# The first two sequences' q/k convolution as products on TensorE, with a new start and a new order

## The chip, the cores and the metric

The kernel runs as one launch on the 8 cores of a Trainium2 chip. Every core has its own TensorE (matrix products, "PE" in the profile, with "PEld" for its weight loads), VectorE ("DVE"), ScalarE ("ACT"), GpSimd ("POOL") and SyncE ("SP", which only starts transfers here), and 16 DMA engines. The cores do not talk to each other. The metric is the device time of the slowest core in microseconds; lower is better.

## What is computed

A decoder of two layers on 32 sequences of 128 tokens and 128 features; each core has four sequences. Six stages follow each other, each with a layer norm ahead and a residual behind:

```python
for stage in (window_attention, context_attention, routed_ffn,      # layer 0
              delta_net, biased_context_attention, quantised_ffn):  # layer 1
    x = x + stage(layernorm(x))
```

The change bears on the fourth, a gated delta rule with a causal convolution of four taps ahead of it. In the reference:

```python
mixed = hidden_states @ W_qkv.T                    # 512 q, 512 k, 1024 v channels
y = conv over the last 4 tokens, per channel       # conv_w: 4 taps for each channel
mixed = silu(y)
z = hidden_states @ W_z.T
beta = sigmoid(hidden_states @ W_b.T)
g = -exp(A_log) * softplus(hidden_states @ W_a.T + dt_bias)
q, k, v = split(mixed)                             # 8 key heads, 16 value heads of 64
S = S * exp(g_t);  delta = (v_t - S k_t) * b_t;  S = S + k_t delta^T;  o_t = S q_t
out = (rmsnorm(o * silu(z)) * norm_weight) @ W_out.T
```

## The kernel before

A core's sequences are b = 0 to 3. Sequence b belongs to lane b mod 2 (two lanes with buffers of their own) and turn b // 2 + 1. Each stage is written as steps per engine; a step is a few instructions for one sequence, it waits on semaphores and raises one at its end. In which order an engine does the steps of all stages and sequences is written out in a table, PLAN: for each step, one number per sequence (0, 1, 2, 3), and the engine does its steps in rising order of these numbers. Steps without a sequence ("extras", such as preparing weights) stand in the same table with one number each. An engine's queue is strictly in order: a step that waits holds up all that stand behind it. The plan interleaves the stages, so that sequence 0 is in the context stage while sequence 3 is still in the window stage; in the delta stage both sequences of turn 1 are worked through, and then those of turn 2.

Loads. All inputs are loaded once, by `T.load` (L69) and `T.issue` (L75 to L80). SP issues them in one order (L2343): x_in0 (two sequences of x), attn_in (four window weights of 64 KB), x_in1 (the other two), context_in, routed_in, quant_in, delta_in, biased_in, quantised_in. ACT issues ident_in and consts_in (headmask, identb, window). Each group has one semaphore, and who needs any of it waits for all of it. delta_in (L1214 to L1225) ends with the projection weights for q and k (wqk, 512 KB), those for v (raw, 512 KB), and four broadcasts: row k of the taps of the v channels, 4 KB, to all 128 partitions of wv[:, k, :].

Start. DVE takes the row moments of the four sequences as x lands (L2376 to L2381, `row_moments` L401), and POOL the roots (L2368 to L2371), all ahead of the first step of the plan. The plan starts with the window stage: `xnT_ps` (L449), `qkv_ps` (L454 to L456), `scores` (mask product L467, masked scores L470), `x_new` (L616).

Weights for the delta stage. `scale_weights_pool` (L1249 to L1254): eight steps on POOL, each multiplies 512 columns of wv by those of raw in place, so that the convolution of v becomes four accumulating products (`project_v` L1395). `turn_taps_dve` (L1260) turns the taps of the q and k channels, `decay_constants_dve` (L1266), `scale_out_act` (L1256) and these all wait for delta_in. In the plan of before, DVE comes to delta_in at `turn_taps_dve`, between the fourth sequence's window `pT_dve.3` and the second sequence's context `second_variance` (L795, with the root on POOL at L783, then `both_deviations` L803); POOL comes to it at the first scaling, ahead of the second sequence's `second_root`.

Opening of the delta stage. `normalise` (L1633), `turn_x` (L1339), `project_gates` (L1335), then `project_qk` (L1341 to L1354): for k and then q, four products of 128x128 in f32 (each is two TensorE instructions). `newest_tap` (ACT, L1519) multiplies the projection by the newest tap, `older_tap` (DVE, L1643) adds the three older ones, four instructions each, and `silu_qk` (L1527) follows. Meanwhile `gate_step_dve` (L1284 to L1301) computes g and beta in 24 small steps for both sequences of a turn, POOL spreads g (`g_rows` L1602), TensorE sums it up (`gram` L1366, L1367), ACT takes the exponent (`exp_gram` L1533), POOL weighs by beta (`weigh` L1610), and with the products of the keys (`key_products` L1380) DVE makes n (`make_n` L1655) and p (`make_p` L1664). Then come `spread_rows` (L1388), `project_v` (L1395) and the solves.

## Time and profile before

| | us |
|---|---|
| median of 3 runs | 421.52 (421.52 to 421.66) |
| the profiled execution | 422.04 |
| its span on the slowest core (core 5) | 420.2 |
| spans of cores 0 to 7 | 415.6, 412.3, 419.8, 415.0, 411.6, 420.2, 407.9, 419.4 |
| PE, DVE, ACT, POOL busy on core 5 | 369.0 (88%), 284.8 (68%), 209.8 (50%), 80.9 (19%) |
| moved by the core's DMA queues | 12.42 MB |

A span runs from a core's first instruction to its last; the time is some 1.8 us longer than the longest span. The profiled core's rows count from that core's own first instruction. PEclk is the granted clock of TensorE as a share of 2.4 GHz; in the first microseconds it reads 1.00 where the record has no entry yet, and there the durations of equal products tell the level. A row of the timeline gives the start, the busy time, engine, line, operation, output<-inputs and, in brackets, how long the engine idled before it and what ended that. DMA share is the mean busy share of a core's 16 DMA engines.

### The profile page before, as it was taken

What the parts mean: (1) busy time and instruction counts of PE and PEld (TensorE: products, weight loads), DVE (VectorE), ACT (ScalarE), POOL (GpSimd) and SP (SyncE); (2) the same over time, 40 slices, a digit from 0 to 9 for tenths busy, and PEclk for the clock granted to TensorE, in tenths of its full rate; (3) what the DMA queues carried; (4) which work ended last, traced back from release to release, by engine and by line L of the source; (5) the groups of instructions that cost most, each with busy time, mean ns of one, the idle gap of its engine ahead of it and who ended that gap; (6) DMA issues with size and microseconds to landing.
All of it is one profiled execution on the core that took longest, in us unless ns stands there. A gap on an engine that the chain in (4) does not pass through costs nothing.

```text
span 420.2 us, 12066 instructions; the slowest of 8 cores (407.9 to 420.2 us)
## 1 busy us (share of the span) xinstructions
PE 369.0 (88%) x5140; PEld 280.6 (67%) x5140; DVE 284.8 (68%) x854; ACT 209.8 (50%) x482; POOL 80.9 (19%) x88
## 2 busy tenths in 40 slices
PE   0899998998999971779977989889889999999996
PEld 0523677997888771334545988774647788778996
DVE  4464878868675769889644256698773657877376
ACT  0221876958856364372122335654604355577671
POOL 2000028302340010860001630512200300410000
PEclk9999999879999966697995979969989999999999
DMA  6994900000000000000000000000000000000000
GB/s 167 272 286 123 237 4 2 2 0 2 1 2 2 1 0 0 3 0 2 2 5 6 3 3 2 2 0 2 5 2 3 5 5 2 2 2 0 2 2 26
DMA packets 11970, 12.42 MB, mean 30 GB/s; under 512 B 4182, under 2 KB 9734, under 8 KB 11916
## 3 DMA queue, kind: packets, MB, share of 16 engines
q1 hardware_dynamic: 11340, 11.42, 9.8%
q8 instruction: 40, 0.66, 0.6%
q10 hardware_dynamic: 576, 0.23, 0.3%
q14 instruction: 14, 0.11, 0.1%
HBM read 11.37 MB, written 0.27 MB: 28 GB/s over the span
## 4 chain that ended last, share of the span: by engine, by line
PE 78%; DVE 10%; ACT 6%; issue 3%; DMA 1%; POOL 1%; SPq 1%; DVEq 0%; POOLq 0%; ACTq 0%
PE ps L1395 7%; PE ps L1451 6%; PE ps L934 6%; PE ps L470 4%; PE ps L1367 3%; PE ps L2191 3%; PE ps L2181 3%; PE ps L1434 3%; PE ps L1487 2%; PE ps L486 2%; DVE s_qk L1643 2%; PE ps L1419 2%; PE ps L1463 2%; PE ps L724 2%; PE ps L1899 2%
## 5 line engine op out<-in xcount | busy, mean ns | idle before, releaser
L414 POOL TENSOR_TENSOR rstd<-spread,minus_half 128x1 f32<-128x1 f32 x20 | 11.6, 580 | 157.2 <-DVE spread L406 157.1
L1395 PE MATMUL ps<-s_wv,s_xnT 128*128 128x512 f32 x64 | 30.9, 633 | 0.0
L1602 POOL TENSOR_TENSOR s_gd<-s_upto,s_gl 128x512 f32<-128x512 f32 x16 | 16.2, 1043 | 58.1 <-DVE s_gl L1284 41.7
L1643 DVE SCALAR_TENSOR_TENSOR s_qk<-ps,s_taps,s_qk 128x127 f32<-128x127 f32 (+2 forms) x96 | 26.3, 340 | 1.5 <-ACT s_qk L1519 0.7
L1618 POOL TENSOR_TENSOR s_norm<-s_norm,minus_half 128x8 f32<-128x8 f32 x8 | 13.9, 1735 | 58.1 <-DVE s_norm L1781 58.1
L1395 PEld LDWEIGHTS ps<-s_wv,s_xnT 128*128 128x128 f32 x64 | 13.3, 208 | 17.5 <-issue 17.4
L1434 PE MATMUL ps<-s_tc,s_qb 32*32 32x32 f32 x1280 | 19.8, 198 | 5.2 <-issue 4.1
L1434 PEld LDWEIGHTS ps<-s_tc,s_qb 32*32 32x32 f32 x1280 | 16.7, 109 | 11.0 <-issue 8.6
L1419 PEld LDWEIGHTS ps<-s_xc,s_n 32*32 32x32 f32 x1280 | 15.6, 109 | 8.6 <-issue 4.5
L1610 POOL TENSOR_TENSOR s_gd<-s_gd,s_beta 128x512 f32<-128x512 f32 x16 | 16.3, 1039 | 24.0 <-ACT s_gd L1533 24.0
L1419 PE MATMUL ps<-s_xc,s_n 32*32 32x32 f32 x1280 | 17.7, 198 | 2.9 <-DVE s_xc L1722 1.6
L1550 ACT ACTIVATE s_v<-ps 128x512 f32<-128x512 f32 (+1 forms) x16 | 9.4, 594 | 18.3 <-PE ps L1395 12.9
L1367 PE MATMUL ps<-s_gd,s_after 128*128 128x512 f32 x32 | 18.1, 651 | 0.0
L2181 PE MATMUL ps<-s_hT,s_w 128*128 128x128 f32 x128 | 16.4, 276 | 0.0
L1575 ACT ACTIVATE s_qb<-ps 32x256 f32<-32x256 f32 x16 | 6.0, 376 | 20.7 <-PE ps L1419 20.6
L1541 ACT ACTIVATE s_nc<-s_n 32x256 f32<-32x256 f32 x32 | 13.3, 414 | 5.0 <-DVE s_n L1655 4.6
L1550 ACT ACTIVATE s_y<-ps 128x512 f32<-128x512 f32 x16 | 9.5, 600 | 12.3 <-PE ps L1463 7.1
L470 PE MATMUL ps<-s_kq,s_qT 32*128 32x512 f32 x32 | 15.7, 1074 | 0.0
L1451 PEld LDWEIGHTS ps<-s_y,s_pt 128*128 128x128 f32 x128 | 14.9, 192 | 1.1 <-issue 1.0
L2181 PEld LDWEIGHTS ps<-s_hT,s_w 128*128 128x128 f32 x128 | 15.4, 192 | 0.4 <-ACT s_hid L2221 0.4
L2191 PE MATMUL ps<-s_w,s_hid 128*128 128x128 f32 x128 | 15.5, 276 | 0.0
L1451 PE MATMUL ps<-s_y,s_pt 128*128 128x128 f32 (+1 forms) x128 | 15.3, 275 | 0.0
(300 smaller groups left out, 978.0 us busy)
## 6 DMA issues: line engine op xcount, KB each, us to landing
s_wv<-in_L_attn_conv SPq DMA_DIRECT2D x4, 512.0 KB
s_n<-in_L_ffn_expert_w SPq DMA_DIRECT2D x1, 1024.0 KB, 6.5
s_wkv<-in_L_xattn_Wkv SPq DMA_DIRECT2D x1, 512.0 KB, 5.5
s_w<-in_L_ffn_w1T SPq DMA_DIRECT2D x1, 512.0 KB
s_w<-in_L_ffn_w2T SPq DMA_DIRECT2D x1, 512.0 KB
s_w<-in_L_ffn_w3T SPq DMA_DIRECT2D x1, 512.0 KB
s_wz<-in_L_attn_WzT SPq DMA_DIRECT2D x1, 512.0 KB
s_wout<-in_L_attn_WoutT SPq DMA_DIRECT2D x1, 512.0 KB
```

What stands on the lines that cost most here:

```text
L470: mm = nc.tensor.matmul(bank(b, k), qT[b][rows, :], kq[b][rows, :, :].rearrange("p a b -> p (a b)"), start=False, stop=True)
L934: mm = nc.tensor.matmul(bank(b, h, 128 * e, 128 * e + 128), lhs(4 * h + e), rhs(4 * h + e), start=(add is None), stop=(add is None or e == 3))
L1367: nc.tensor.matmul(bank, after[:, :], gd[l][:, 4 * c:4 * c + 4, :].rearrange("p h n -> p (h n)"), start=False, stop=True).then_inc(g["gram ...
L1395: mm = nc.tensor.matmul(low(l, h), xnT[sequence(l, turn)][:, k:k + 128], wv[:, k, 512 * h:512 * h + 512], start=(k == 0), stop=(k == TAPS ...
L1419: mm = nc.tensor.matmul(high(l, h, 32 * i, 32 * i + 32)[q + right:q + right + 32, :], n_[l][q:q + 32, EACH * h + i, q + right:q + right + ...
L1434: mm = nc.tensor.matmul(high(l, h, 256 + 32 * i, 288 + 32 * i)[to, :], qb[l][from_, EACH * h + i, :], tc[l][from_, EACH * h + i, :], start ...
L1451: mm = nc.tensor.matmul(bank(l, h, some.start, some.stop)[outs, :], lhsT(l, EACH * h + i), flat_of(rhs[l], h)[rows, some], start=True, sto ...
L1550: nc.scalar.activation(out[l][first_row:128, EACH * h:EACH * h + EACH, :], bank(l, h)[first_row:128, :], func).then_inc(g[signals_it][l], 1)
L1610: nc.gpsimd.tensor_tensor(gd[l][:, 4 * c:4 * c + 4, :], gd[l][:, 4 * c:4 * c + 4, :], beta[:, sequence(l, turn), 4 * c:4 * c + 4].unsqueez ...
L1643: mm = nc.vector.scalar_tensor_tensor(out=qk[l][:, c, age:], in0=ps[l][:, 128 * c:128 * c + 128 - age], scalar=taps[:, TAPS - 1 - age, c:c ...
L2181: mm = nc.tensor.matmul(bank(b, k % 2, 128 * r, 128 * r + 128), w1[:, 4 * k + r, :], hT[b][:, :], start=True, stop=True)
L2191: mm = nc.tensor.matmul(bank(b, h, 128 * (e % 4), 128 * (e % 4) + 128), hid[b][:, 2 * e + c, :], w2[:, 2 * e + c, :], start=(c == 0), stop ...
```

## The change

- Transfers: attn_in goes from SP's queue to ACT's, between ident_in and consts_in; x_in1 follows x_in0 on SP.
- The first moments and first roots become steps of the plan.
- TensorE makes 14 bf16 products of 128x512 on a tile of ones before it waits for ident_in, and ACT makes one Exp before its first step (so that its table is loaded).
- A new tile wqk4 (2 MB) is filled by four more broadcasts of 512 KB, the taps of the q and k channels, in delta_in ahead of the four for wv. POOL multiplies it by wqk: `scale_weights_pool` has 16 steps now.
- In turn 1 (sequences 0 and 1) `project_qk` makes four accumulating products per 128 channels, on x shifted by the tap's age; `silu_qk` reads PSUM; `newest_tap` and `older_tap` do nothing. Turn 2 is as before.
- PLAN has new numbers throughout. DVE comes to delta_in at `decay_constants_dve`, now behind the fourth sequence's window `stats` and the third sequence's context `sub.0`; `turn_taps_dve` stands later. ACT's `scale_out_act` stands behind the second sequence's context `q`. POOL's order around it is: the second sequence's window `rstd` and `second_root`, three scalings, the fourth's window `rstd`, seven scalings, the fourth's `second_root`, one scaling; then three scalings ahead of the routed stage's first `xs`, and two between two `rstd` of the routed stage.

```diff
@@ window_attention
+    def first_moments(b):
+        def step(dve):
+            dve.wait_ge(*T.x_in[b // LANES])
+            row_moments(nc, T, dve, T.shared["norm"][b % LANES], NORM_STEPS * (b // LANES), b)
+        return step
+    def first_root(b):
+        def step(pool):
...
@@ delta_net
-    wqk, wv = sb("wqk", [128, 1024]), sb("wv", [128, TAPS, 1024])
+    wqk, wqk4, wv = sb("wqk", [128, 1024]), sb("wqk4", [128, TAPS, 1024]), sb("wv", [128, TAPS, 1024])
...
     loads += [(wqk[:, :], A["L1_attn_WqkvT"][:, 0:1024]), (raw[:, :], A["L1_attn_WqkvT"][:, 1024:2048])]
+    loads += [(wqk4[:, k, :], A["L1_attn_conv"][k:k + 1, 0:1024].to_broadcast([128, 1024])) for k in range(TAPS)]
     loads += [(wv[:, k, :], A["L1_attn_conv"][k:k + 1, 1024:2048].to_broadcast([128, 1024])) for k in range(TAPS)]
-    W_STEPS = 2 * TAPS + 1 + 1
+    W_STEPS = 4 * TAPS + 1 + 1
...
     def scale_weights_pool(k, c):
             pool.wait_ge(w_in, w_all)
-            columns = slice(512 * c, 512 * c + 512)
-            nc.gpsimd.tensor_tensor(wv[:, k, columns], wv[:, k, columns], raw[:, columns], ALU.mult).then_inc(w_step, 1)
+            columns = slice(512 * (c % 2), 512 * (c % 2) + 512)
+            w, plain = (wqk4, wqk) if c < 2 else (wv, raw)
+            nc.gpsimd.tensor_tensor(w[:, k, columns], w[:, k, columns], plain[:, columns], ALU.mult).then_inc(w_step, 1)
...
                 for c in range(4 * half, 4 * half + 4):
-                    mm = nc.tensor.matmul(ps[l][:, 128 * c:128 * c + 128], wqk[:, 128 * c:128 * c + 128],
-                                          xnT[b][:, TAPS - 1:], start=True, stop=True)
+                    if turn == 1:
+                        for k in range(TAPS):
+                            mm = nc.tensor.matmul(ps[l][:, 128 * c:128 * c + 128], wqk4[:, k, 128 * c:128 * c + 128],
+                                                  xnT[b][:, k:k + 128], start=(k == 0), stop=(k == TAPS - 1))
+                    else:
+                        mm = nc.tensor.matmul(ps[l][:, 128 * c:128 * c + 128], wqk[:, 128 * c:128 * c + 128],
+                                              xnT[b][:, TAPS - 1:], start=True, stop=True)
...
         def silu_qk(half):
+                if turn == 1:
+                    act.wait_ge(g["qk_ps"][l], at["qk_ps"] + done(turn, 1 - half))
+                    nc.scalar.activation(some, low(l, half), ACT.Silu).then_inc(g["qk"][l], 1)
...
         def older_tap(half, age):
             def step(l, turn):
+                if turn == 1:
+                    return
...
@@ decoder
-            T.issue(nc.sync, "x_in0 attn_in x_in1 context_in routed_in quant_in delta_in biased_in quantised_in")
+            T.issue(nc.sync, "x_in0 x_in1 context_in routed_in quant_in delta_in biased_in quantised_in")
...
+            pe.wait_ge(T.constants_set, 2)
+            for _ in range(WARM_UP):
+                nc.tensor.matmul(T.bank(B - 1, 1), T.ones1[:, :], T.ones1[:, :].unsqueeze(1).to_broadcast([128, 4, 128]), start=True, stop=True)
             pe.wait_ge(*ident_in)
...
-            T.issue(nc.scalar, "ident_in consts_in")
+            T.issue(nc.scalar, "ident_in attn_in consts_in")
+            act.wait_ge(T.constants_set, 1)
+            nc.scalar.activation(T.warm[:, :], T.minus_half[:, :], ACT.Exp)
```

## Rows read from the trace of the kernel before

**Rows 1.** Spans of the cores, with the mean granted clock of TensorE.

```profile
core 0: 415.6 us, clock 0.914
core 1: 412.3 us, clock 0.934
...
core 5: 420.2 us, clock 0.923
```

**Rows 2.** Masked scores of the window stage, cores 0 and 5: ns min/median/max, first and last start.

```profile
L470 PE MATMUL ps<-s_kq,s_qT x32: 587/640/974, 15.6 to 38.3; 32*128 32x512 f32 x32
...
L470 PE MATMUL ps<-s_kq,s_qT x32: 587/1056/1217, 15.4 to 50.2; 32*128 32x512 f32 x32
```

**Rows 3.** Timeline of POOL around delta_in's landing: core 0 (three rows), core 1, core 5.

```profile
58.66 1.26 POOL L1253 TENSOR_TENSOR s_wv<-s_wv,s_wv_raw 128x512 f32<-128x512 f32 x1 [5.51 <-DMA s_wv<-in_L_attn_conv]
...
60.72 7.41 POOL L1253 TENSOR_TENSOR s_wv<-s_wv,s_wv_raw 128x512 f32<-128x512 f32 x6
...
71.88 0.55 POOL L783 TENSOR_TENSOR s_second<-s_second,minus_half 128x1 f32<-128x1 f32 x1 [2.15 <-DVE s_second L798]
...
61.33 1.26 POOL L1253 TENSOR_TENSOR s_wv<-s_wv,s_wv_raw 128x512 f32<-128x512 f32 x1 [4.53 <-DMA s_wv<-in_L_attn_conv]
...
65.00 1.28 POOL L1253 TENSOR_TENSOR s_wv<-s_wv,s_wv_raw 128x512 f32<-128x512 f32 x1
```

**Rows 4.** Timeline of VectorE on core 0 at the same place.

```profile
58.62 0.85 DVE L1263 STREAM_TRANSPOSE s_taps<-s_tap_rows 32x32 f32<-32x32 f32 x4 [5.49 <-DMA s_wv<-in_L_attn_conv]
...
62.01 1.22 DVE L803 TENSOR_TENSOR rstd<-rstd,s_second 128x1 f32<-128x1 f32 x1
```

**Rows 5.** Windows on cores 0, 1, 4: busy per engine, then PEclk, DMA share, GB/s.

```profile
44.00:60.00 16.00, 12.72 (x126) 10.06 (x122) 7.89 (x30) 9.77 (x41) 2.92 (x4) 1.00 0.89 129
...
44.00:60.00 16.00, 15.21 (x187) 11.64 (x185) 10.16 (x34) 12.73 (x52) 2.75 (x5) 1.00 0.88 168
...
48.00:56.00 8.00, 8.00 (x92) 6.33 (x91) 3.77 (x15) 6.49 (x31) 1.92 (x4) 1.00 0.98 318
```

**Rows 6.** Timeline of SP on core 5: one of the four window weights.

```profile
1.65 0.42 SPq L80 DMA_DIRECT2D s_wq<-in_L_attn_Wq  x1
```

**Rows 7.** One line on core 0: ns min/median/max, first and last start.

```profile
L803 DVE TENSOR_TENSOR rstd<-rstd,s_second x4: 150/156/1215, 44.3 to 76.0; 128x1 f32<-128x1 f32 x4
```

**Rows 8.** Timeline of core 5 from the delta stage's opening to the first n.

```profile
150.17 0.60 DVE L1633 TENSOR_SCALAR s_xn<-x,moments,rstd 128x128 f32<-128x128 f32 x2 [1.46 <-ACT s_w L1048]
...
152.40 3.75 PE L1351 MATMUL ps<-s_xnT,s_wqk 128*128 128x128 f32 x16
...
161.06 3.17 DVE L1643 SCALAR_TENSOR_TENSOR s_qk<-ps,s_taps,s_qk 128x127 f32<-128x127 f32 x12
...
168.34 5.09 POOL L1602 TENSOR_TENSOR s_gd<-s_upto,s_gl 128x512 f32<-128x512 f32 x5 [16.33 <-DVE s_beta L1284]
...
170.43 0.61 PE L1366 MATMUL ps<-s_causal,identb 128*128 128x512 bf16 x1 [9.55 <-POOL s_gd L1602]
...
170.83 1.91 PE L1367 MATMUL ps<-s_gd,s_after 128*128 128x512 f32 x2
...
176.01 2.04 POOL L1610 TENSOR_TENSOR s_gd<-s_gd,s_beta 128x512 f32<-128x512 f32 x2 [0.59 <-ACT s_gd L1533]
...
178.46 1.28 DVE L1655 TENSOR_TENSOR s_n<-ps,s_gd 128x512 f32<-128x512 f32 x2
```

**Rows 9.** Windows of core 5 in that stretch, columns as in group 5.

```profile
151.00:158.00 7.00, 6.91 (x33) 6.56 (x33) 4.67 (x21) 5.04 (x16) 0.55 (x1) 0.52 0.00 0
158.00:161.00 3.00, 1.58 (x12) 1.24 (x11) 2.86 (x14) 2.10 (x9) 0.00 (x0) 1.00 0.00 0
161.00:171.00 10.00, 0.57 (x2) 0.48 (x3) 9.90 (x44) 3.54 (x7) 2.66 (x3) 0.50 0.01 2
```

**Rows 10.** Chain of waits, core 5, at the projection of v: start, us, what.

```profile
191.46 8.80 PE ps L1395 x16
...
202.56 6.87 PE ps L1395 x16
```

More of the change, by code:

```diff
@@ L1524, in step @@
             def step(l, turn):
-                act.wait_ge(g["conv"][l], at["conv"] + 3 * done(turn, 1 - half))
                 some = qk[l][:, 4 * half:4 * half + 4, :]
-                nc.scalar.activation(some, some, ACT.Silu).then_inc(g["qk"][l], 1)
+                if turn == 1:
+                    act.wait_ge(g["qk_ps"][l], at["qk_ps"] + done(turn, 1 - half))
+                    nc.scalar.activation(some, low(l, half), ACT.Silu).then_inc(g["qk"][l], 1)
+                else:
+                    act.wait_ge(g["conv"][l], taps_added(5 - 3 * half))
+                    nc.scalar.activation(some, some, ACT.Silu).then_inc(g["qk"][l], 1)
             return step
@@ L2320, in decoder @@
         T.minus_half = T.keep("minus_half", [128, 16])
-        T.iota8 = T.keep("iota8", [128, 8])
+        T.iota8, T.warm = T.keep("iota8", [128, 8]), T.keep("warm", [128, 16])
         T.ident, T.identb = T.keep("ident", [128, 128]), T.keep("identb", [128, 128], BF16)
@@ L2330, in decoder @@
         T.banks = lambda b: T.ps[b % LANES][:, 1024 * (b // LANES):1024 * (b // LANES) + 1024]
-        x_in = [T.load(f"x_in{k}", [(T.x[:, b, :], A["x"][b]) for b in range(LANES * k, LANES * k + LANES)]) for k in range(TURNS)]
+        T.x_in = [T.load(f"x_in{k}", [(T.x[:, b, :], A["x"][b]) for b in range(LANES * k, LANES * k + LANES)]) for k in range(TURNS)]
         ident_in = T.load("ident_in", [(T.ident[:, :], A["ident"])])
@@ L2378, in _ @@
                 nc.vector.memset(ones, 1.0).then_inc(T.constants_set, 1)
-            for b in range(B):
-                dve.wait_ge(*x_in[b // LANES])
-                row_moments(nc, T, dve, norm[b % LANES], NORM_STEPS * (b // LANES), b)
             run(dve, "vector", stages)
```

114 lines of the change are left out of this document (62 added, 52 removed), and 287 rows, old and new, of the table PLAN.

## The prediction

> **What bounds the kernel now.** First the spans of the cores: the time is the slowest core's, and cores 0, 1 and 5 need 415.6, 412.3 and 420.2 us for the same work [rows 1]. That asks for a line that differs between two cores. The masked scores of the window stage do: a product takes 640 ns on core 0 and 1056 on core 5, at the maximum 1217 [rows 2]. That is the 1.2 GHz level against the 2.4 GHz one. Core 5 stays at the lower level for most of this stage; by the table of spans above, cores 2 and 7 are as long as it, and I count them with it.
>
> The warm cores do not keep what they win. On cores 0 and 1 POOL's first scaling of the value weights starts at 58.66 and 61.33, after 5.51 and 4.53 us of idling for the last transfer of delta_in [rows 3]. VectorE waits for the same semaphore at turn_taps_dve, 5.49 us on core 0 [rows 4], and most of the context stage stands behind it in VectorE's order. Core 5 gets there at 65.00 without a wait [rows 3]. So two limits lie side by side: the clock on the cold cores, the landing of delta_in on the others. From the first scaling to the end of the span it is 356.9 us on core 0 (415.6 - 58.66), 351.0 on core 1 and 355.2 on core 5.
>
> What lands last are four broadcasts of 512 KB, one row of taps sent to 128 partitions each. While they run, from 44 to 60 us, core 0's DMA engines are busy for 0.89 of the time and move only 129 GB/s, core 1's 168; core 4's move 318 from 48 to 56 [rows 5]. They are limited by the reading, not by when they are issued.
>
> **The change part by part.**
>
> *Four more broadcasts, 2 MB (2097 KB).* They stand in delta_in ahead of the four for the value weights, so the one semaphore comes later by what they take. At core 0's 129 GB/s that is 16.2 us, at core 4's 318 it is 6.6, at core 1's 168 it is 12.5 [rows 5]. I take core 1's, the later to land of the two slow ones: 61.3 + 12.5 = 73.8. No core of before sent eight broadcasts while seven others did so too, so both ends stay in the range.
>
> *Four window weights from SP's queue to ACT's.* Each held SP for 0.42 us, 1.7 in all [rows 6]. So delta_in may be issued up to 1.7 us earlier; or nothing comes of it, because the broadcasts run at the pace of the reading. I take 1.0. Here the Trainium skill speaks against a gain: "DMA: Bandwidth & Descriptors" (Issuing engines are not separate DMA queues) says that transfers started on several engines share the same 16 DMA engines and that only issue time is saved. The busy DMA engines agree; by that rule alone the sum below would be 1.0 higher. On ACT's queue the four put headmask, identb and window back by about 1.7 us; they are needed by the scores and the mask product ahead of them, the first at 15.4 [rows 2], and the projections before it hide that; without that cover it is the 1.7 us.
>
> *x first, moments as steps, table load and fourteen products ahead.* Their aim can be read from the rows: x_in1's place behind the weights, and cold scores. A cold bf16 product of 512 columns takes 0.61 us [rows 8], fourteen 8.5. Whether they lift the clock on cores 2, 5 and 7 no row shows; if so those cores gain up to their lag (65.00 against core 0's arrival at 58.66 - 5.51 = 53.15, some 12 us). But whatever a core wins ahead of the landing it now spends waiting: with the landing at 72.8 even core 5 of before (65.00 [rows 3]) would wait 7.8 us. I cost the whole start at nothing, gain or loss: the cover is the wait itself, and a loss of up to 7.8 us stays hidden too. If the cover is gone (a cheap landing) the start decides again, in the first rival.
>
> *What is queued behind the new wait.* VectorE now waits at decay_constants_dve, behind the third sequence's context sub.0; some 17 of its context steps have moved ahead of the wait. ACT waits at scale_out_act, later than these. POOL waits at its first scaling, now behind the second sequence's second_root; after it come two more scalings, the last window root, seven scalings, and then the last sequence's second_root. At 1.235 us each (7.41 for six [rows 3]) this is 10 x 1.24 + 0.55 = 13.0 us from landing to that root, against 71.88 - 58.66 = 13.2 before [rows 3]. I take -0.2: this chain is not shortened by the new order. The rest of the span behind the first scaling was 356.9 on core 0 and 351.0 on core 1, which landed later, 354.0 in the mean; with a still later landing more is out of the way, so I take 353.0.
>
> *Eight more scalings on POOL.* 8 x 1.24 = 9.9 us; ten lie in the 13.0 us above, and the last five stand among the routed steps, where POOL has little to do; cost nothing, and 5 x 1.24 = 6.2 us at delta's entrance if that cover goes. Beside the scalings one VectorE instruction, both_deviations, took 1.22 us where its median is 0.16 [rows 4, 7]. The Trainium skill's "SBUF — State Buffer" (SBUF: two separate sides) has a rule for it that speaks against the change: a VectorE instruction with two SBUF inputs and a GpSimd one exclude each other for their whole length. By it each added scaling can hold VectorE back once; 1.06 us per seven scalings here would make 1.2 for eight, and the sum 1.2 higher.
>
> *The delta opening.* Before, on core 5, TensorE projects from 152.40, VectorE then adds 48 older taps (0.264 each, 3.17 for twelve) among the gate steps, POOL gets the first gates at 168.34 after 16.33 us of idling, and TensorE starts the grams at 170.43 after 9.55 us, 20.3 us after normalise at 150.17 [rows 8]. After: 64 products of two instructions each in place of 16. A cold instruction takes 0.234 (3.75 for 16), a warm one an estimated half of it, 0.117. The clock was at its lower level (0.52) from 151 to 158 and at the full one in the next 3 us [rows 9]; so 5.3 us cold do 23 of the 128 instructions, and 105 warm ones take 12.3: the projections end 2.2 + 5.3 + 12.3 = 19.8 after normalise, with the small products of the gates about 20.5. The grams begin no earlier than before. What is won comes behind: gates ready 8 us earlier, VectorE free, and TensorE warm at the grams, before which the clock had fallen while TensorE waited (0.50 from 161 to 171 [rows 9]). From 20.5 on I estimate for two grams 1.3 (half of the 2.5 that gram.0 took cold: 0.61 for its first product and 1.91 for its next two [rows 8]), two weighings 2.0 on POOL, an exp of as many columns taken as one weighing, 1.0, and 1.3 for n.0 itself [rows 8]: 26.1 for the first n where it was 29.6 (178.46 + 1.28 - 150.17): 3.5 us. project_v ran 8.80 on the first lane and 6.87 on the second [rows 10]; if TensorE arrives warm, 1.9 more. I take 3.5 + 0.9 = 4.4, with 2.0 and 5.4 as ends (the lower one leaves the grams at half pace). Turn 2 is unchanged and moves along.
>
> **The sum**, for a core like 0 or 1: landing 73.8 - 1.0, then 353.0 - 0.2 - 4.4, is a span of 421.2. The profiled execution took 422.04 at a span of 420.2, so 1.8 lies around it: 423.0. The median of the runs was 0.5 lower, at 421.52: **422.5 us**, +0.2%.
>
> **The rivals.**
> 1. *The broadcasts are cheap* (core 4's price 6.6 [rows 5]): landing 67.9, 5.9 less, 416.6. For it: core 4's rates. Against: cores 0 and 1 stayed at 129 and 168. The start's work then shows. Chance 0.20.
> 2. *The taps on VectorE were the whole limit of the opening*: 48 x 0.264 = 12.7 us go, TensorE's added time takes 2.7 back, 10.0 instead of 4.4: 416.9 (411.0 with rival 1). For it: VectorE busy 9.90 of 10 us [rows 9]. Against: the grams' start, above. Chance 0.10.
> 3. *Slower: the broadcasts saturate.* Eight cores reading two rows of 4 KB 128 times at core 0's 129 GB/s: landing 61.3 + 16.2 = 77.5, no issue gain (+1.0), the rest 354.0, opening gain 2.0: 73.8 becomes 77.5, in all 3.7 + 1.0 + 1.0 + 2.4 = 8.1, 430.6. The time passes that of before from a landing of 72.8 on, counted as in the sum. For it: DMA engines as full at 129 GB/s as at 318. Chance 0.18.
> 4. *Slower: TensorE becomes the bound.* If the opening stays cold, 128 x 0.234 = 30.0 against the 17.6 above: 12.4 later, 434.9. Against: the rise at 158, with TensorE busy 6.91 of the 7 us before [rows 9]. Chance 0.05.
> 5. *The warm-up does not do what it says* and cores 2, 5 and 7 stay cold: they come to the landing at 65, before it; the others set the time: 422.5 again. Chance 0.05.
>
> **How the numbers follow.** The forecast holds 0.42, with 418.5 to 426.5 as its own range. The range over all, 411.5 to 430.5, takes in rivals 1, 2 and nearly all of 3; it leaves out both cheap cases together and rival 4. A difference within 0.2% (420.7 to 422.4) is about what a measurement of this kernel can tell from none. Faster: 0.18 of rival 1, 0.09 of 2, 0.11 of the forecast: 0.38. Same: 0.02 + 0.01 + 0.09, and 0.02 of rival 5: 0.14. Slower: 0.22 of the forecast, 0.18, 0.05 and 0.03: 0.48.
>
> **What would show it.** POOL's first scaling at 70 to 76 us on all cores, with an idle time of 10 us or more that a DMA ends, and the same at decay_constants_dve, would confirm the landing; at 62 to 68, rival 1. Window scores at 640 ns on cores 2, 5 and 7 would confirm the warm-up; then spans of all cores should lie within some 5 us. In the opening, the first gram about 20 us after normalise and n three us earlier. The prediction is wrong if POOL does not wait for delta_in: then the time falls by the whole difference of the landing.

## The result and the profile after

The changed kernel is **slower**. Its profiled execution took 434.56 us at a span of 432.7 (before: 422.04 at 420.2), another 432.75. The ratio to the kernel before, in alternating runs on one chip, is 1.0284 [1.0231, 1.0337]. Executions in which one die ran at a lower granted clock than the other, or that took over 1.5% longer than the fastest of their kernel, are left out of every ratio and every time below (the profiles of e12, e13 and e14 are of such executions); where too few remain there is no ratio, and stretches are read instead. I had forecast 422.5, with 411.5 to 430.5 as range.

The table of spans of the changed kernel answers to [rows 1].

```profile
core 0: 418.9 us, clock 0.927
core 1: 432.2 us, clock 0.889
core 2: 420.7 us, clock 0.931
core 3: 426.9 us, clock 0.916
core 4: 432.7 us, clock 0.893
```

Cores 5 and 7 lie with 0 and 2, core 6 with 3. Cores 1 and 4 set the time. Masked scores of the window stage, core 0 and then core 4, in the form of [rows 2]:

```profile
L489 PE MATMUL ps<-s_kq,s_qT x32: 587/640/692, 16.7 to 40.5; 32*128 32x512 f32 x32
...
L489 PE MATMUL ps<-s_kq,s_qT x32: 587/1056/1217, 17.7 to 50.6; 32*128 32x512 f32 x32
```

Core 4 stays at the lower clock, as core 5 did before, and the first product starts 1 to 2 us later than in [rows 2], not earlier. The reason stands in core 4's timeline of the start:

```profile
1.09 5.57 PE L2398 MATMUL ps<-ones 128*128 128x512 bf16 x14 [1.09 <-DVE ones L2419]
...
4.07 0.98 ACTq L81 DMA_DIRECT2D window<-in_window  x1
...
12.60 0.60 DVE L589 TENSOR_SCALAR s_xn<-x,moments,rstd 128x128 f32<-128x128 f32 x2 [5.42 <-DMA window<-in_window]
...
13.09 0.66 PE L468 MATMUL ps<-ident,s_xn 128*128 128x128 f32 x2 [6.43 <-DVE s_xn L589]
```

The fourteen products run, then TensorE idles 6.43 us. That idling does not set the cold cores apart: cold core 1 idles 5.97 us, warm core 2 7.30. VectorE's very first window step waits for the whole group consts_in, whose last member (window) now lands at 12.57 (4.07 + 8.50, row of the chain below). The landing of delta_in shows on POOL, cores 0, 3 and 4, as in [rows 3]:

```profile
65.80 1.28 POOL L1277 TENSOR_TENSOR s_wqk<-s_wqk 128x512 f32<-128x512 f32 x1 [6.72 <-DMA s_wv<-in_L_attn_conv]
...
78.74 0.55 POOL L803 TENSOR_TENSOR s_second<-s_second,minus_half 128x1 f32<-128x1 f32 x1
...
64.78 1.27 POOL L1277 TENSOR_TENSOR s_wqk<-s_wqk 128x512 f32<-128x512 f32 x1 [4.75 <-DMA s_wv<-in_L_attn_conv]
...
69.14 1.27 POOL L1277 TENSOR_TENSOR s_wqk<-s_wqk 128x512 f32<-128x512 f32 x1
...
76.73 0.55 POOL L420 TENSOR_TENSOR rstd<-spread,minus_half 128x1 f32<-128x1 f32 x1 [3.87 <-DVE spread L412]
...
85.98 0.55 POOL L803 TENSOR_TENSOR s_second<-s_second,minus_half 128x1 f32<-128x1 f32 x1
```

Six cores wait for the transfer (4.75 to 9.88 us) and start at 64.8 to 69.5. Cores 1 and 4, the cold ones, arrive at 68.5 and 69.1 and do not wait. VectorE on core 0, at the place of [rows 4]:

```profile
65.06 0.88 DVE L2174 SCALAR_TENSOR_TENSOR s_n<-s_w,s_half,s_n 128x128 f32<-128x128 f32 x3
...
66.47 0.64 DVE L1292 TENSOR_SCALAR s_endless<-s_decay 128x16 f32<-128x16 f32 x1
67.14 1.19 DVE L1294 TENSOR_SCALAR s_decay<-s_decay 128x16 f32<-128x16 f32 x1
...
70.08 1.22 DVE L815 SCALAR_TENSOR_TENSOR s_second<-moments,rstd 128x1 f32<-128x1 f32 x1 [0.31 <-POOL rstd L420]
...
71.79 3.42 DVE L2174 SCALAR_TENSOR_TENSOR s_n<-s_w,s_half,s_n 128x128 f32<-128x128 f32 x3
```

On core 0, VectorE does not wait for delta_in at L1292 at all (core 6 alone waits there, 2.4 us). But three products of the same shape take 0.88 before POOL multiplies and 3.42 while it does. Windows of core 0 (columns as in [rows 5]) show what follows on TensorE; the last row is the first product behind its long idle time, from core 0's timeline:

```profile
48.00:56.00 8.00, 7.63 (x83) 6.47 (x83) 6.54 (x23) 6.47 (x24) 2.20 (x4) 1.00 0.93 208
...
70.00:75.00 5.00, 0.99 (x5) 0.43 (x4) 4.89 (x6) 4.63 (x13) 5.00 (x5) 0.92 0.01 2
75.00:80.00 5.00, 3.76 (x18) 3.76 (x19) 3.79 (x10) 1.77 (x6) 5.00 (x6) 0.50 0.01 3
80.00:85.00 5.00, 5.00 (x26) 5.00 (x25) 3.88 (x13) 2.12 (x6) 0.53 (x1) 0.50 0.00 0
...
90.00:95.00 5.00, 5.00 (x32) 4.86 (x31) 1.09 (x3) 1.56 (x5) 0.00 (x0) 0.50 0.00 0
...
76.24 3.67 PE L744 MATMUL ps<-s_v,s_pT 77*128 77x65 f32 x16 [4.22 <-DVE s_pT L859]
```

TensorE gets 0.99 us of work in 70 to 75, waits for VectorE, and then runs at half clock until beyond 90. The chain of waits of core 4 (start, us, what) has the same places:

```profile
4.07 8.50 DMA window<-in_window
...
81.56 3.33 DVE s_n L2174 x3
85.93 3.68 PE ps L744 x16
```

The opening of the delta stage, core 0, at the places of [rows 8], and a window for [rows 9]:

```profile
153.74 0.60 DVE L1671 TENSOR_SCALAR s_xn<-x,moments,rstd 128x128 f32<-128x128 f32 x2 [1.29 <-ACT s_w L1068]
...
155.75 9.01 PE L1377 MATMUL ps<-s_xnT,s_wqk 128*128 128x128 f32 x64 [0.15 <-ACT s_ba L1540]
...
162.76 8.03 POOL L1640 TENSOR_TENSOR s_gd<-s_upto,s_gl 128x512 f32<-128x512 f32 x8 [7.18 <-DVE s_gl L1308]
...
168.75 3.82 PE L1377 MATMUL ps<-s_xnT,s_wqk 128*128 128x128 f32 x32
...
175.86 2.04 POOL L1648 TENSOR_TENSOR s_gd<-s_gd,s_beta 128x512 f32<-128x512 f32 x2 [5.07 <-ACT s_gd L1571]
...
177.93 0.69 DVE L1695 TENSOR_TENSOR s_n<-ps,s_gd 128x512 f32<-128x512 f32 x1 [0.20 <-POOL s_gd L1648]
```

```profile
165.00:172.00 7.00, 7.00 (x65) 7.00 (x65) 1.65 (x3) 2.00 (x7) 5.79 (x6) 1.00 0.00 0
```

The projections end 18.8 us after normalise begins (168.75 + 3.82 - 153.74), and both instructions of n.0 are done at 24.9 (177.93 + 0.69 - 153.74) where it was 29.6 before. TensorE is at the full clock.

**Where the 12.5 us are.** I cut each span at steps that every kernel here has: the last of the window stage's 16 mask products begins (two are missing in the record of some cores); the last residual of the context stage; the last of the routed stage; the end. Slowest core before (5) against slowest core after (4), in us:

| | before | after | difference |
|---|---|---|---|
| to the last mask product | 49.3 | 49.7 | +0.4 |
| from there to the context stage's end | 56.5 | 72.1 | +15.6 |
| routed stage | 42.9 | 42.0 | -0.9 |
| delta stage and all behind it | 271.5 | 268.9 | -2.6 |
| span | 420.2 | 432.7 | +12.5 |

The two ends of the largest term, core 5 before and then core 4 after (mask products, last residual of the context stage), and windows of the stretch between them:

```profile
L467 PE MATMUL ps<-window,identb x16: 379/634/634, 14.4 to 49.3; 128*128 128x512 bf16 x16
L859 DVE TENSOR_TENSOR x<-x,ps x4: 277/278/284, 94.7 to 105.5; 128x128 f32<-128x128 f32 x4
49.30:105.80 56.50, 53.29 (x477) 45.84 (x476) 45.57 (x158) 43.52 (x134) 17.81 (x21) 0.91 0.06 14
...
L486 PE MATMUL ps<-window,identb x16: 379/607/634, 16.7 to 49.7; 128*128 128x512 bf16 x16
L879 DVE TENSOR_TENSOR x<-x,ps x4: 287/288/288, 105.8 to 121.5; 128x128 f32<-128x128 f32 x4
49.70:121.80 72.10, 61.21 (x480) 52.51 (x479) 51.27 (x158) 43.80 (x136) 25.45 (x27) 0.81 0.26 54
```

The mean granted clock of the stretch falls from 0.91 to 0.81, for nearly the same number of products (477 and 480). At full clock but for a half-clock part, that is some 10 us at half clock before and 27 after (2 x 0.09 x 56.5 and 2 x 0.19 x 72.1); half of the difference, an estimate of 8 to 9 us, is what the clock takes of the 15.6.

### The profile page after: what moved, and what is told of

Its sections match the earlier page's. It is cut to its first block, busy times and chain, and to the rows that moved or that the text cites. A ratio compares the mean times of both kernels' runs of the same rounds, so it can differ in the third digit from the quotient of the medians.

```text
span 432.7 us, 12227 instructions; the slowest of 8 cores (418.7 to 432.7 us)
## 1 busy us (share of the span) xinstructions
PE 384.3 (89%) x5250; PEld 295.2 (68%) x5250; DVE 278.7 (64%) x806; ACT 206.0 (48%) x467; POOL 91.9 (21%) x96
## 4 chain that ended last, share of the span: by engine, by line
PE 71%; DVE 13%; ACT 7%; issue 3%; POOL 3%; DMA 2%; ACTq 1%; DVEq 0%
PE ps L1483 6%; PE ps L954 6%; PE ps L1427 5%; PE ps L1377 4%; PE ps L2221 3%; PE ps L489 3%; PE ps L2231 3%; PE ps L1466 3%; PE ps L1451 3%; PE ps L744 2%; PE ps L1495 2%; PE ps L1399 2%; DMA window<-in_window 2%; PE ps L505 2%; POOL s_norm L1656 1%
## 5 line engine op out<-in xcount | busy, mean ns | idle before, releaser
L1451 PEld LDWEIGHTS ps<-s_xc,s_n 32*32 32x32 f32 x1280 | 16.5, 111 | 13.7 <-issue 9.5
L1451 PE MATMUL ps<-s_xc,s_n 32*32 32x32 f32 x1280 | 19.1, 200 | 4.5 <-issue 3.4
L1377 PE MATMUL ps<-s_xnT,s_wqk 128*128 128x128 f32 x128 | 17.7, 307 | 0.0
L1377 PEld LDWEIGHTS ps<-s_xnT,s_wqk 128*128 128x128 f32 x128 | 17.3, 222 | 0.1
L1588 ACT ACTIVATE s_y<-ps 128x512 f32<-128x512 f32 x16 | 9.4, 595 | 15.4 <-PE ps L1495 10.2
L1399 PE MATMUL ps<-s_gd,s_after 128*128 128x512 f32 x32 | 16.3, 592 | 0.0
L744 PE MATMUL ps<-s_v,s_pT 77*128 77x65 f32 x64 | 12.2, 362 | 4.1 <-DVE s_pT L859 3.8
L2231 PE MATMUL ps<-s_w,s_hid 128*128 128x128 f32 x128 | 15.6, 277 | 0.0
L2221 PEld LDWEIGHTS ps<-s_hT,s_w 128*128 128x128 f32 x128 | 15.4, 192 | 0.0
L1683 DVE SCALAR_TENSOR_TENSOR s_qk<-ps,s_taps,s_qk 128x127 f32<-128x127 f32 (+2 forms) x48 | 13.4, 340 | 3.0 <-ACT s_qk L1553 2.5
```

What stands on the lines that cost most here:

```text
L744: mm = nc.tensor.matmul(bank(b, h, (DH + 1) * c, (DH + 1) * c + DH + 1), pT[b][:, C * h + c, :], v[b][:, 2 * c + h, :], start=True, stop=True)
L1377: mm = nc.tensor.matmul(ps[l][:, 128 * c:128 * c + 128], wqk4[:, k, 128 * c:128 * c + 128], xnT[b][:, k:k + 128], start=(k == 0), stop=(k ...
L1399: nc.tensor.matmul(bank, after[:, :], gd[l][:, 4 * c:4 * c + 4, :].rearrange("p h n -> p (h n)"), start=False, stop=True).then_inc(g["gram ...
L1451: mm = nc.tensor.matmul(high(l, h, 32 * i, 32 * i + 32)[q + right:q + right + 32, :], n_[l][q:q + 32, EACH * h + i, q + right:q + right + ...
L1588: nc.scalar.activation(out[l][first_row:128, EACH * h:EACH * h + EACH, :], bank(l, h)[first_row:128, :], func).then_inc(g[signals_it][l], 1)
L2221: mm = nc.tensor.matmul(bank(b, k % 2, 128 * r, 128 * r + 128), w1[:, 4 * k + r, :], hT[b][:, :], start=True, stop=True)
```

## The experiments

The theories were: the loss comes from the *start* (the waits for whole groups); from *POOL's scalings*, which hold VectorE; from the *landing* of delta_in; from the *order of the steps* around the context stage; or from the *convolution* itself. The table shows what all runs are read by; ranges over the eight cores of the profiled execution.

| kernel | last mask product | first scaling | context end | routed stage | span | ratio to before |
|---|---|---|---|---|---|---|
| before | 37.1-49.5 | 54.3-65.1 | 93.8-105.8 | 43 | 407.9-420.2 | 1 |
| after | 39.2-49.7 | 64.8-69.5 | 110.4-121.8 | 42 | 418.7-432.7 | 1.0284 [1.0231, 1.0337] |
| e1 | 39.3-49.4 | 59.4-68.9 | 111.3-121.5 | 42 | 419.6-432.6 | 1.0235 [1.0195, 1.0275] |
| e2 | 39.2-49.6 | 68.6-79.0 | 110.1-120.5 | 42 | 417.0-432.5 | none |
| e3 | 40.1-47.7 | 126.6-136.9 | 108.3-118.6 | 46-48 | 422.1-433.5 | 1.0204 [1.0127, 1.028] |
| e5 | 36.7-50.0 | 52.5-65.7 | 93.2-106.1 | 45 | 411.2-427.5 | 1.014 [1.0071, 1.0209] |
| e6 | 37.8-48.3 | 65.9-69.5 | 111.7-122.2 | 42 | 419.6-430.8 | 1.0176 [1.0129, 1.0222] |
| e7 | 33.5-44.5 | 63.9-70.0 | 110.0-116.8 | 42 | 417.6-427.5 | 1.0082 [1.0048, 1.0116] |
| e8 | 36.9-49.6 | 58.1-65.3 | 98.8-107.0 | 45 | 410.3-418.2 | **0.9924 [0.987, 0.9978]** |
| e9 | 39.0-48.9 | 59.8-68.3 | 107.0-116.9 | 43 | 417.9-435.0 | 1.0234 [1.0169, 1.03] |
| e10 | 33.4-35.4 | 54.6-61.0 | 102.2-105.9 | 43 | 414.3-421.0 | none |
| e11 | 35.3-46.9 | 56.9-62.6 | 97.6-103.1 | 45 | 407.2-415.2 | 0.9927 [0.9841, 1.0012] |
| e12 | 39.3-45.5 | 61.3-68.7 | 114.5-121.4 | 42 | 426.1-441.1 | none |
| e13 | 36.4-46.7 | 52.1-65.5 | 92.9-107.3 | 43 | 407.8-425.4 | none |
| e14 | 39.9-49.5 | 63.3-71.1 | 103.1-112.0 | 47 | 419.7-432.6 | none |
| e15 | 33.4-43.7 | 54.2-64.5 | 94.2-104.5 | 48-50 | 410.1-419.9 | 0.9995 [0.9933, 1.0057] |

**The start.** *e1: constants ahead of the window weights on ACT's queue.*

```diff
-            T.issue(nc.scalar, "ident_in attn_in consts_in")
+            T.issue(nc.scalar, "ident_in consts_in attn_in")
```

> The changed kernel with consts_in issued ahead of attn_in on ACT's queue, nothing else. Theory A (the start): VectorE's first window step waits for all of consts_in, which landed at 12 us behind the four window weights, so TensorE stood idle for 6 us after its fourteen products and cores 1 and 4 fell back to the lower clock. Then normalise starts at 8 to 9 us, the idle time after the products is under 3 us, no core stays cold in the window stage, and the slowest core comes to 422 to 427 us (423 to 429 the time). Rival B (the landing of delta_in holds everything): the start is hidden behind it and the cold cores, which did not wait for it, are no slower than the others; the time stays at 432 to 434.

434.15 us; the start is as late as it was. The timeline of e1, core 3:

```profile
7.64 0.60 DVE L589 TENSOR_SCALAR s_xn<-x,moments,rstd 128x128 f32<-128x128 f32 x2
...
12.80 0.66 PE L468 MATMUL ps<-ident,s_xn 128*128 128x128 f32 x2 [6.27 <-DMA s_wo<-in_L_attn_Wo]
```

VectorE begins 5 us earlier, and TensorE's first step now waits for the other group, to the same time. The cure missed: whichever group stands last on ACT's queue holds up the first product, here until 11.7 to 13.0 us over the cores.

*e6: loads of before, no products and no Exp ahead.*

```diff
-            T.issue(nc.sync, "x_in0 x_in1 context_in routed_in quant_in delta_in biased_in quantised_in")
+            T.issue(nc.sync, "x_in0 attn_in x_in1 context_in routed_in quant_in delta_in biased_in quantised_in")
...
-            for _ in range(WARM_UP):
...
-            T.issue(nc.scalar, "ident_in attn_in consts_in")
+            T.issue(nc.scalar, "ident_in consts_in")
...
-            nc.scalar.activation(T.warm[:, :], T.minus_half[:, :], ACT.Exp)
```

> The changed kernel with the loads in the order of before (attn_in on SP between x_in0 and x_in1, ACT only ident_in and consts_in) and without the fourteen products and the early Exp; the order of the steps stays the changed one. Theory A (the new start loses some 3 us on every core, because the window weights and constants share the engines with the context's loads and land at 12 us): first normalise at about 9 us, first scores at 14.5 instead of 16 to 17, the context stage ends 2 to 3 us earlier and the time falls to 429 to 431. Rival E (the order of the steps in the window and context stages is what costs; the start is hidden): the context stage ends at 108 to 121 as in the changed kernel and the time stays at 432 to 434.

431.34: mask products from 14.2 again, as before, but the context stage still ends at 111.7 to 122.2. This run sets the new start against the start of before: 1.1% by the ratios (1.0284 to 1.0176), 1.9 us by the profiled spans. The rest of the loss stays.

*e7: the weights back on SP, behind x; products and Exp kept.*

```diff
-            T.issue(nc.sync, "x_in0 x_in1 context_in routed_in quant_in delta_in biased_in quantised_in")
+            T.issue(nc.sync, "x_in0 x_in1 attn_in context_in routed_in quant_in delta_in biased_in quantised_in")
...
-            T.issue(nc.scalar, "ident_in attn_in consts_in")
+            T.issue(nc.scalar, "ident_in consts_in")
```

> The changed kernel with attn_in on SP right behind x_in1 and ACT with ident_in and consts_in alone; products, Exp and order of the steps stay. Theory A: what normalise and the projections need lands by 7 to 8 us, TensorE idles under 3 us after its fourteen products instead of 6 to 7, and the clock holds: no core with scores at 1056 ns, spans within 6 us of each other, slowest core 420 to 424. Rival F (the clock falls back whatever the start does, since the window stage itself has gaps): some cores still at the lower level until 45 us, slowest core 428 to 431.

426.81. By the ratios 2.0% of the change's 2.8% are gone (1.0284 to 1.0082); by the profiled spans 5.2 us. That is more than the new start had cost: here the mask products begin at 10.1 to 11.9, earlier than in both. The timeline of e7, core 0:

```profile
2.77 3.34 PE L2398 MATMUL ps<-ones 128*128 128x512 bf16 x10
...
7.92 0.41 PE L468 MATMUL ps<-ident,s_xn 128*128 128x128 f32 x2 [1.81 <-DMA s_wo<-in_L_attn_Wo]
...
68.46 0.17 DVE L1292 TENSOR_SCALAR s_endless<-s_decay 128x16 f32<-128x16 f32 x1 [7.68 <-DMA s_wv<-in_L_attn_conv]
...
68.50 1.26 POOL L1277 TENSOR_TENSOR s_wqk<-s_wqk 128x512 f32<-128x512 f32 x1 [15.20 <-DMA s_wv<-in_L_attn_conv]
```

TensorE waits 1.81 in place of 6.43, and seven cores instead of six are warm. And here the wait appears that I had predicted for the changed kernel: VectorE 7.68 and POOL 15.20 us for delta_in. The warm cores gain nothing (core 0's span is 421.0 against 418.9): they arrive earlier and wait.

*e13: this start alone on the kernel before* (nothing else of the change).

```diff
-            T.issue(nc.sync, "x_in0 attn_in x_in1 context_in routed_in quant_in delta_in biased_in quantised_in")
+            T.issue(nc.sync, "x_in0 x_in1 attn_in context_in routed_in quant_in delta_in biased_in quantised_in")
...
+            for _ in range(WARM_UP):
...
+            nc.scalar.activation(T.warm[:, :], T.minus_half[:, :], ACT.Exp)
```

> The kernel before with the mended start alone: x_in0, x_in1, attn_in on SP, fourteen products and the early Exp, nothing else. If the clock is what makes cores 2, 5 and 7 the slowest: all cores warm, each held by delta_in's landing (55 to 61), slowest 413 to 416, 415 to 418 the time. If the products do not hold the clock: 421 to 423.

427.91 and 429.16, no ratio; both lie above every time of the kernel before in the same series (420.1 to 425.96), so no gain shows, and I had expected 415 to 418 or 421 to 423. Its mask products begin at 10.1 to 12.0, but on cores 1, 3 and 6 the last one only at 45 to 47: the products ahead don't keep every core at the full clock.

**POOL's scalings.** *e2: eleven of them moved behind the fourth sequence's second_root; e3: fourteen moved behind the routed stage's xs.*

```diff
-            "scale_weights_pool.0.0": (59.02,), "scale_weights_pool.0.2": (60.10,), "scale_weights_pool.1.0": (61.18,),
...
+            "scale_weights_pool.0.0": (70.42,), "scale_weights_pool.0.2": (70.44,), "scale_weights_pool.1.0": (70.46,),
...
+            "scale_weights_pool.0.0": (115.05,), "scale_weights_pool.0.2": (115.07,), "scale_weights_pool.1.0": (115.09,),
```

(the first new line is e2's, the second e3's.)

> The changed kernel with the eleven scalings that POOL makes in the context stage put right behind the fourth sequence's second_root instead of three and seven ahead of it. Theory A (POOL's queue): the root that stood behind ten scalings (79 to 86 us) comes at some 72 to 80, the context stage ends some 8 us earlier and the time falls to 424 to 428. Rival B (the landing itself): POOL's scalings and whatever needs delta_in come when they came, the context stage ends as late as before (110 to 122), and the time stays at 432 to 434. Rival C (VectorE is held while POOL multiplies): the eleven scalings now lie beside the rest of the context work, VectorE is held there instead, and half or less of the 8 us is won: 429 to 431.

> The changed kernel with fourteen of the sixteen scalings moved behind the routed stage's last xs on POOL, out of the context stage altogether. Theory A (POOL's queue) and rival C (VectorE held while POOL multiplies) both say that the context stage ends 10 to 14 us earlier on every core (at 98 to 110) and the time falls to 420 to 424; by C some 3 us of that come back in the routed stage. Rival B (the landing): the context stage ends as late as before, 432 to 434. If the scalings come too late for the delta stage, its opening waits for POOL and the time rises instead.

e2 431.75 and 434.32, e3 430.95 to 435.27. In e2 the context stage ends at 110.1 to 120.5, within 1.3 us of the changed kernel's. In e3 cold cores go from 72.1 us between the last mask product and the context end to 68.0 (core 3: 115.7 - 47.7), so the scalings cost some 4 there; the routed stage takes 46 to 48 instead of 42, and all is given back. The scalings' place is not the loss.

**The landing.** *e9: the four new broadcasts behind biased_in, their eight scalings late.*

```diff
-    loads += [(wqk4[:, k, :], A["L1_attn_conv"][k:k + 1, 0:1024].to_broadcast([128, 1024])) for k in range(TAPS)]
...
+    T.tap_loads = [(wqk4[:, k, :], A["L1_attn_conv"][k:k + 1, 0:1024].to_broadcast([128, 1024])) for k in range(TAPS)]
...
+    w_in, w_all = T.load("biased_in", loads + T.tap_loads)
```

> The changed kernel with the four new broadcasts loaded last (waited for by their own eight scalings alone, which stand behind the routed stage's last xs) and only the value's scalings left at their places. Rival B (landing) and theory A (POOL's queue) both say: POOL's first scaling at 55 to 61, the context stage ends 6 to 12 us earlier than in the changed kernel, 422 to 427. Theory E (the order of the steps): the context stage still ends at 106 or later on warm cores and 115 or later on cold ones, 429 to 433.

434.53. The first scaling of warm cores starts at 60 to 61, the context stage ends 3 to 5 earlier, and the time is unchanged. *e10: e7 and e9 together*, so this in addition:

```diff
+            T.issue(nc.sync, "x_in0 x_in1 attn_in context_in routed_in quant_in delta_in biased_in quantised_in")
...
+            T.issue(nc.scalar, "ident_in consts_in")
```

> The changed kernel with attn_in on SP behind x_in1 (e7) and the four new broadcasts loaded last with their scalings behind the routed xs (e9). If start and landing are limits in series (each alone left the other: e7's cores waited 7.7 us for delta_in, e9's came late from the window stage), both gone together give more than the sum of both alone: window done at 58 to 59, context at 101 to 103 on warm cores, 411 to 416. If instead the changed order of the context stage is a limit of its own that hides both, the context ends at 108 or later and the time stays at 424 to 428.

421.08 and 422.78, no ratio: about the kernel before, where I had expected 411 to 416. The profiled spans are 414.3 to 421.0: all cores warm, and the context stage ends at 102.2 to 105.9, where e7 has 110.0 to 116.8 and e9 107.0 to 116.9. Start and landing are two limits in series; removing one uncovers the other.

**The order of the steps.** *e14: the changed kernel with the context stage's steps in the order of before; e15: e10 with the same.*

Of the vector steps of "context", for example:

```diff
-            "both_deviations": (42.19, 51.71, 45.28, 72.40), "k": (42.95, 54.55, 46.26, 76.30),
+            "both_deviations": (42.66, 55.35, 48.32, 67.67), "k": (42.86, 56.10, 48.82, 69.13),
```

(places in the order, not times: the fourth sequence's steps go forward, the second's and third's back.)

> The changed kernel with the steps of the context stage alone in the order of before (on all engines), nothing else. Theory H (the changed order of the context steps is the cause: it puts the first three sequences' last steps behind the fourth's scores, TensorE runs out of work at 70 to 76 us, its clock falls and stays low to 98): from the last window step to the end of the context 32 to 38 us instead of 46, 424 to 428. Rival I (the cause lies in what surrounds them: VectorE held by the scalings, the steps of the weights): still 43 or more, 431 to 435.

> e10 (start mended, taps last) with the context stage's steps in the order of before. Theory H: the stretch from the last window step (58 to 60 us) to the end of the context falls from 44 to 33 to 38 us, context at 92 to 97, 409 to 414. Rival I: 101 or later, as e10, 417 to 421.

e14 424.58 (one execution, against 432.75 and 434.56 of the changed kernel), no ratio; e15 418.01 to 423.85, as fast as before, where I had expected 409 to 414. From the last mask product to the context end, cold core 1 of e14 needs 60.1 (109.6 - 49.5) where the changed kernel has 72.1; e15's cold cores 60.8. The routed stage takes 47 and 48 to 50 in place of 42 to 43. In e14 that is 12 won and 5 given back, 7 net, on one core; part of it is work that moves into the routed stage. In e15 it is less: e9, with the taps last too, already has 68.0 on its cold cores, so the order wins 7 there and gives 6 to 7 back. The windows of the stretch (e14, core 1) show where the 12 come from, the granted clock (0.94 for 0.81), and fewer products (455 for 480):

```profile
49.50:109.60 60.10, 51.14 (x455) 41.74 (x453) 47.82 (x145) 38.60 (x128) 23.59 (x24) 0.94 0.36 70
```

What keeps e15 from more are cores 1 and 4, cold again (spans 419.9 and 419.7, the others 410.1 to 413.9).

*e12: the weight preparation of the quantised stage (L2160 to L2187) in the order of before.*

```diff
-            "scale_dve.0": (56.79,), "cut_dve.0": (57.19,), "scale_dve.1": (62.37,), "cut_dve.1": (65.64,), "cut_dve.2": (73.00,),
+            "scale_dve.0": (61.24,), "cut_dve.0": (61.64,), "cut_dve.1": (62.74,), "cut_dve.2": (67.84,), "cut_dve.3": (69.98,),
```

> The changed kernel with the preparation of the quantised stage's weights (row sizes, signs, cuts and quantising on ACT and VectorE) at the numbers of the order of before, nothing else. Theory E1 (the changed order puts this work between the context steps, TensorE idles from 70 to 78 us behind it and its clock then stays low to 98): the stretch from the last window step to the end of the context stage falls from 46 to 36 to 42 us, 424 to 430. Rival E2 (it is the order of the context steps themselves, or the scalings beside them): the stretch stays at 45 or more and the time at 432 to 435.

429.26 (one execution), no ratio; from window end to context end 47.9 to 54.2 us, the changed kernel 46.1 to 50.9. The stretch is not shorter: those instructions are held, but their place alone does not explain it. Whether the one time, 3 to 5 us below the changed kernel's, is a gain stays open.

**The convolution.** *e5: the kernel before with the convolution on TensorE, its taps loaded last, scalings late, everything else as it was.*

```diff
+                    if turn == 1:
+                        for k in range(TAPS):
+                            mm = nc.tensor.matmul(ps[l][:, 128 * c:128 * c + 128], wqk4[:, k, 128 * c:128 * c + 128],
...
+    w_in, w_all = T.load("biased_in", loads + T.tap_loads)
```

> The kernel before with the convolution of turn 1 on TensorE and nothing else of the change: start and order as before, the four broadcasts for q and k loaded last of all and waited for by their eight scalings alone, which stand behind the routed stage's last xs. Theory A (the convolution itself wins, the rest of the change loses): the delta opening is 3 to 5 us shorter and the context stage as before: 416 to 419. Rival D (the opening wins nothing, TensorE's added products take what VectorE gives back): 421 to 423.

428.47 to 431.33. The front is as before (context end 93.2 to 106.1), and the delta stage with all behind it takes 275.4 in the mean of the cores, against 271.2 before and 267.6 in the changed kernel. The convolution alone loses, where I had expected 416 to 419 or 421 to 423. The opening shows how (core 3):

```profile
152.37 0.60 DVE L1665 TENSOR_SCALAR s_xn<-x,moments,rstd 128x128 f32<-128x128 f32 x2 [1.46 <-ACT s_w L1062]
161.23 4.03 POOL L1634 TENSOR_TENSOR s_gd<-s_upto,s_gl 128x512 f32<-128x512 f32 x4 [7.02 <-DVE s_gl L1302]
173.30 2.07 ACT L1556 ACTIVATE s_qk<-ps 128x512 f32<-128x512 f32 x4
180.69 1.28 DVE L1689 TENSOR_TENSOR s_n<-ps,s_gd 128x512 f32<-128x512 f32 x2
```

POOL has the first gates 8.9 us after normalise, as early as in the changed kernel, and yet n.0 is done at 29.6 (180.69 + 1.28 - 152.37), as before. In the order of before, ScalarE makes four SiLUs (173.30) ahead of the grams' exponent, which comes at 176.93, 24.6 after normalise; in the changed kernel one, and the exponent at 21.0.

*e8: e5 with the changed order from the delta stage on.* Start, window, context and routed stages are those of before.

```diff
-            "normalise": (132.25, 131.81, 134.93, 135.31), "gate_dve.1.0": (133.76,), "gate_dve.1.1": (134.44,),
+            "normalise": (137.47, 137.03, 144.24, 142.63), "gate_dve.1.0": (138.64,), "gate_dve.1.1": (139.20,),
```

> Start, window, context and routed stages and their weight steps in the order of before, from the delta stage on in the changed order; the convolution of turn 1 on TensorE, its taps loaded last and their eight scalings behind the routed xs. Theory E (the changed order of the context stage is what costs, the changed delta order wins): the context ends at 94 to 106 as before, the first two sequences' delta stage takes 129 to 132 us (133 before), the second two's 85 and the rest 51.6 (53.3 before): 417 to 420, faster than the kernel before. Rival G (the convolution loses wherever it stands, as it did alone, and the later order does not mend that): delta 134 and more, 424 to 428.

419.56 (419.26 to 419.98), 0.9924 [0.987, 0.9978]: **0.8% below the kernel before**, with an interval that leaves out 1, and far below the changed kernel. The table of spans of e8:

```profile
core 0: 416.8 us, clock 0.959
...
core 3: 410.3 us, clock 0.958
...
core 7: 418.2 us, clock 0.930
```

Delta and behind take 266.7, 8.7 less than in e5, by the order from the delta stage on alone. Whether that order would win as much without the convolution was not run. On cold core 0 the stretch from the last mask product to the context end is 55.6 again, at a granted clock of 0.94:

```profile
49.60:105.20 55.60, 51.68 (x476) 44.17 (x476) 45.30 (x157) 43.04 (x134) 17.78 (x21) 0.94 0.35 70
```

*e11: e8 with e7's start.*

```diff
-            T.issue(nc.sync, "x_in0 attn_in x_in1 context_in routed_in quant_in delta_in biased_in quantised_in")
+            T.issue(nc.sync, "x_in0 x_in1 attn_in context_in routed_in quant_in delta_in biased_in quantised_in")
...
+            for _ in range(WARM_UP):
```

> e8 (front in the order of before, convolution of turn 1 on TensorE, taps last) with the mended start: x_in0, x_in1, attn_in on SP, fourteen products and the early Exp. If the products hold the clock, no or one core is cold in the window stage and the slowest core falls from 418 to 411 to 414, held by delta_in's landing at 55 to 61 and 38 to 42 us behind it: 412 to 416. If the clock falls back all the same: 418 to 420 as e8.

416.3 to 422.45 (four executions), 0.9927 [0.9841, 1.0012]. Its profiled spans, 407.2 to 415.2, are the lowest of all, with five cores cold until 45 to 47. Whether it beats e8 stays open.

## Why the prediction was right or wrong

**The sign** was the likeliest of the three, the size was not: 434.6 against 422.5, outside the range. And the sign came by luck: I got slower from a landing at 72.8, which did not come. With 69.5, the latest start of a core that waited, my own sum gives 419.2 (69.5 + 348.4 + 1.8 - 0.5), faster than before.

**First failing step: "I cost the whole start at nothing, gain or loss".** Against the start of before it costs 1.9 us by the spans and 1.1% by the ratios (e6); e7's better start gives back 5.2 us and 2.0%. Two things went wrong in it. I let headmask, identb and window be "needed by the scores and the mask product ahead of them, the first at 15.4", and so hidden. The semaphore belongs to the group, and the first step of VectorE waits for it: 12.60 instead of about 7.6 (e1). And the cover, the wait for delta_in, does not exist on cold cores; cores 1 and 4 stay at the lower clock in the window stage. Why these two is not shown: all eight cores idle 5.7 to 7.3 us behind the fourteen products. They arrive at 68.5 and 69.1, after or with the landing, and set the time. I had priced rival 5 (cold cores stay cold) as harmless, because I put the landing behind them. My mark for the warm-up, 640 ns on cores 2, 5 and 7, was met there, and showed nothing: other cores were cold.

**Second failing step, and the larger: "I take 353.0" for the rest of the span behind the first scaling.** With the -0.2 and -4.4 I had 348.4; core 0 measured 353.1 (418.9 - 65.80), core 4 363.6 (432.7 - 69.14). I noted that some 17 of VectorE's context steps had moved ahead of the wait and let the rest of the order cost nothing. On cold cores it costs 15.6 us to the context end, where the granted clock falls from 0.91 to 0.81. To the end of the routed stage, so that work moved between the two stages does not count, cold cores need 99.4 from the last mask product before and 114.1 after. With the whole front of before (e8: start, landing and order) it is 100.4; with the order of the context steps alone (e14, one core) 107.1; with the taps last (e9) 110.9; with both and e7's start (e15) 110.3. So the loss lies in the new front, up to 7 of its 14.7 us in the order of the context steps and some 3 in the four broadcasts and their scalings; these don't add up, and what the rest of the order does stays open.

In the trace of core 0 this is VectorE held by POOL at 71.79 (3.42 for 0.88), TensorE idle for 4 of 5 us behind it, and half clock until beyond 90. On core 4 the held instructions (L2160 0.72 for 0.17, L2162 1.19 for 0.18, L815 1.29 for 0.21, L2174) make 0.6 + 1.0 + 1.1 + 2.5 = 5.2. The Trainium skill's rule that I cited, "SBUF — State Buffer" (SBUF: two separate sides), agrees with L815 and L2174, which read two SBUF tensors, at 3.6 where my sum has 1.2 by it; L2160 and L2162 were held as well and read one, of which the rule as I put it says nothing. But e3, without these scalings, still needs 68.0 at a granted clock of 0.85, so this alone is not the loss.

**The landing: right mechanism, too dear.** 64.8 to 69.5, where I had 72.8. Counted from core 1's 61.3, the four broadcasts cost 3.5 to 8.2; core 4's price (6.6, rival 1) was the nearer row. From 48 to 56 us core 0 got 208 GB/s, where it had 129 before. From landing to the fourth sequence's second_root I had 13.0; core 0 shows 12.94 (78.74 - 65.80). By my own mark ("at 62 to 68, rival 1") most cores fell to rival 1, and yet the time did not fall: rival 1 had left the rest unchanged too. On cores 1 and 4 POOL did not wait for delta_in, and the time did not fall either, as my last sentence had it.

**The delta opening: right in its numbers, by another mechanism in part.** Projections done at 18.8 (I had 19.8), POOL's gates 9.2 us earlier (8), n.0 done 4.7 earlier (3.5), grams at the full clock. Delta and all behind it is 3.6 shorter in the mean (271.2 to 267.6); I had 4.4, with 2.0 and 5.4 as ends. That the 3.6 lie near is luck: 1.7 of them lie behind the delta stage (53.3 to 51.6), which leaves 1.9, under my lower end. And I had n.0 earlier because the gates come earlier; in e5 they come as early and n.0 does not. Only with the stage's own new order, which I had not priced, does n.0 follow (e8: 24.6 to 24.9).

**Rivals 2, 3, 4.** Taps as the whole limit (10.0 won): no, 4.7 at n.0. Saturation at 77.5: no. TensorE the bound: no, 0.84 to 1.00 granted in core 0's opening; that rival 4's 434.9 lies next to the measured time is chance.

## What to carry to other kernels

A load that is moved is priced at the first step that waits for any member of its group, on each engine, not where its own data is read. "Hidden by the wait" has to be asked core by core: the cores that don't wait set the time, and when one limit is taken away the next in series has to be priced at once (e7, e9 and e10). When a whole order of steps is written anew, each stage's stretch between two fixed steps is a term of the sum; taking it over from before is a choice that needs a bound.

## What was not expected of the hardware

With the same products ahead, other cores are cold in each run, one profiled execution each: none in e10, one in e7, two in e15, five in e11, and two in the changed kernel, though all eight of its cores idled 5.7 to 7.3 us behind the products. With four more broadcasts to come, core 0 got 208 GB/s from 48 to 56 us, where it had 129 with four alone. And a VectorE instruction on 128x16 elements took 1.19 us instead of 0.17 beside POOL's products, as did one of 128x1 (1.22 for 0.21).
